# Two-layer MoE and attention kernel: later norms in the second layer's FFN, more unread products, and down products of rounded parts in units 14 to 17

## Chip, cores and metric

The kernel runs on the 8 cores of one Trainium2 chip. Each core works on its own part of the batch and exchanges nothing with the others. The time is the device time of the slowest core, in microseconds (us). TensorE (PE) multiplies, VectorE (DVE), ScalarE (ACT) and GpSimd (POOL) work on elements, SyncE (SP) issues most DMAs. TensorE's clock has two levels, 1.2 and 2.4 GHz.

## What is computed

The input has 16 sequences of 256 tokens with 128 features. A macaron block of each of two layers adds a mixture-of-experts FFN, an attention and a second FFN to the stream:

```python
x = x + 0.5 * _L0_ffn_ref(_layernorm(x, axis=-1), ...)
x = x + _L0_attn_ref(_layernorm(x, axis=-1), L0_attn_Wqkv, L0_attn_Wout)
x = x + 0.5 * _L0_ffn_ref(_layernorm(x, axis=-1), ...)
x = x + 0.5 * _L1_ffn_ref(_layernorm(x, axis=-1), ...)
x = x + _L1_attn_ref(_layernorm(x, axis=-1), ...)
x = x + 0.5 * _L1_ffn_ref(_layernorm(x, axis=-1), ...)
```

The first layer's FFN has 8 experts of width 512 and a shared one, each `square(relu(x @ w_fc.T)) @ w_proj.T`; the two best experts of a token count, with their softmax weights. Its attention has 16 heads of 64 and a window of 64. The second layer's FFN has 64 experts of width 64 with SiLU and a shared one; the best 8 count, with normalized sigmoids. Its attention has 16 heads of 8 in 4 groups, and a window of 64. All is float32 to the reference's precision.

## The kernel before

Each core holds two sequences, which are called batches here, and goes through six phases: F0, A0, F0, F1, A1, F1 (numbers 0 to 5), each with the first batch and then the second. The stream `x` stays in SBUF as tokens by features, 128 x 256 for a batch.

An FFN phase runs in units. A unit is two 128-wide pieces of hidden width for the 256 tokens of a batch. F0 has 18 units, F1 has 17 (unit 0 half as wide). A unit's up products are made in three products of rounded parts (`three`, lines 1340 to 1342): a float32 operand is split into a high part in fp32r and the rest, `hi` and `lo`, and the product of the two `lo` parts is left out. ScalarE applies the activation (L812). In F0 it squares the result (L820), and the down product of the unit is made in float32 (L1460). In F1, VectorE multiplies by the gate (L1212, L1215); units 7 to 15 (`WHOLE`) have float32 down products (L1462), the others split the hidden values (`hi` by ScalarE, L828, `lo` by VectorE, L1159, or POOL, L684) and make three products. Down products run `LAG` = 5 units behind the up products.

In F0, an expert gets its tokens already multiplied by their gates: `xe` (by ScalarE, L790, and POOL, L674) is turned on TensorE (`turn_xe`, L1392), split into `xehi` (L802) and `xelo` (L1152), and used for a pair of experts, four units. In F1 the gates are turned (`turn_cw`, L1399 and L1404), and spread over the partitions by products (L1563) for the first units, by DMA for the rest.

Beneath the units, `prepare` of each engine does the norm, router and gates of the item that comes next, at fixed units: statistics (`stats`, L1015), normalized tokens (`xn`, L1029), their turn on TensorE (`turn_xn`, L1352), the split (`xthi` L754, `xtlo` L1035), router products (`route`, L1373 and L1374), then gate steps, whose units `GATE_DVE` lists. An attention phase runs 16 heads and a tail of 7 steps: scores (L1679, L1681), masks and maxima (L1244), exponentials (L911), division (L735), the turn of the probabilities (L1690), values (L1713, L1715) and, at the end, the output product `y` (L1656). The tail also has the norm and router of the next FFN's first batch, at steps `A_STATS` and so on. The add of `y` to `x` (L1273) is made later, beneath the first units of the next FFN.

At the start, while weights arrive, `keep_warm` (L1347) runs products whose result nobody reads. Weights that have to be split arrive in pieces: SP's DMA into a stage buffer, `hi` by POOL (L654) or ScalarE (L856), `lo` by VectorE (L1004).

There is no scheduler: every engine takes its instructions in the order in which they are written, with semaphore waits in between. What stands ahead in an engine's queue holds up what stands behind.

## Time and profile before

| | us |
|---|---|
| median of 3 runs | 393.74 (393.47 to 393.79) |
| the profiled execution | 393.52 |
| its span (slowest core, core 7) | 391.7 |
| spans of the eight cores | 389.0 to 391.7 |
| TensorE busy on core 7 | 367.4 (94%) |
| ScalarE / VectorE / POOL busy | 270.3 / 218.3 / 109.0 |

The profile is of one execution; all rows are of core 7 where they don't name another. The span is from the first to the last instruction of a core. A row of a timeline gives the start, the time until its end, the engine, line and operation, the written and the read tile, the shape, and how many like ones in a row it groups (x14). In brackets stands the idle time of the engine ahead of it and what ended it. Products are pipelined, so they overlap: the distance of two starts is what one costs. The granted clock of a stretch (PEclk) is a share of full speed.

### The profile page before, as it was taken

The page shows a single profiled execution, that of the slowest core. Times are in us where ns is not written, and L with a number is a line of the kernel's source. Part 1 is how long each engine was busy: PE and PEld are TensorE (multiplying, and loading weights), DVE is VectorE, ACT ScalarE, POOL GpSimd, SP SyncE. Part 2 cuts the span into 40 slices and gives each one's busy share as a digit, 9 for nine tenths or more (in the row PEclk, how much of TensorE's full clock was granted, in tenths as well). Part 3 has the DMA queues.
Part 4 walks back from the last instruction along what each step waited for, and adds up shares of the span by engine and source line. Part 5 has one row for each costly group of instructions (what it writes and reads, how often), then busy time and mean ns, then how long its engine had stood idle before and what let it go on. Part 6 is the DMA issues. An engine that isn't in the chain of part 4 may idle for free.

```text
span 391.7 us, 7831 instructions; the slowest of 8 cores (389.0 to 391.7 us)
## 1 busy us (share of the span) xinstructions
PE 367.4 (94%) x2612; PEld 316.7 (81%) x2612; DVE 218.3 (56%) x775; ACT 270.3 (69%) x667; POOL 109.0 (28%) x217
## 2 busy tenths in 40 slices
PE   7899999999999888999999899899799989799996
PEld 5799989976777578998999899898476657799995
DVE  4443142056565734343563986944978765876852
ACT  2697887577876548888887566544879776665641
POOL 2722130024434433361300400210757650100100
PEclk9999999999999999999999999999799989999999
DMA  6992013000000000342043643420000000720620
GB/s 166 310 247 79 0 52 110 2 2 2 1 3 2 1 2 14 109 122 81 22 89 95 161 82 87 116 74 3 0 3 2 2 1 8 190 80 11 186 95 13
DMA packets 16666, 25.69 MB, mean 66 GB/s; under 512 B 2193, under 2 KB 7826, under 8 KB 16626
## 3 DMA queue, kind: packets, MB, share of 16 engines
q1 hardware_dynamic: 16626, 25.19, 23.8%
q8 instruction: 21, 0.34, 0.4%
q14 instruction: 19, 0.16, 0.1%
HBM read 24.66 MB, written 0.52 MB: 64 GB/s over the span
## 4 chain that ended last, share of the span: by engine, by line
PE 77%; DVE 10%; ACT 5%; issue 5%; POOL 2%; DMA 1%; DVEq 0%; ACTq 0%; POOLq 0%
PE bank L1460 15%; PE bank L1340 11%; PE bank L1341 10%; PE bank L1342 10%; PE bank L1462 8%; PE bank L1690 4%; PE bank L1713 4%; PE bank L1656 3%; PE bank L1679 2%; DVE masked L1244 2%; DVE h_f L1215 2%; PE bank L1392 2%; PE bank L1681 2%; DVE xn L1029 2%; ACT probs L911 2%
## 5 line engine op out<-in xcount | busy, mean ns | idle before, releaser
L812 ACT ACTIVATE r_f<-bank 128x512 f32<-128x512 f32 (+1 forms) x140 | 81.9, 587 | 39.0 <-PE bank L1342 37.2
L1460 PE MATMUL bank<-h,w0d 128*128 128x256 f32 x288 | 74.2, 380 | 0.4 <-ACT acc_sb L762 0.4
L911 ACT ACTIVATE probs<-masked,negmax 128x128 f32<-128x128 f32 (+1 forms) x128 | 53.5, 421 | 19.4 <-DVE negmax L1244 18.9
L735 POOL TENSOR_SCALAR probs<-probs,rsums 128x128 f32<-128x128 f32 (+1 forms) x128 | 50.7, 410 | 44.2 <-DVE rsums L1258 43.9
L1244 DVE CUSTOM_DVE_ANT_0 masked<-bank,consts 128x128 f32<-128x128 f32 (+1 forms) x128 | 36.0, 319 | 48.4 <-PE bank L1681 47.7
L1460 PEld LDWEIGHTS bank<-h,w0d 128*128 128x128 f32 x288 | 49.4, 190 | 4.6 <-ACT h L820 0.7
L1340 PE MATMUL bank<-xehi,w0hi 128*128 128x256 f32 x128 | 46.0, 359 | 1.4 <-DVE xelo L1152 1.4
L820 ACT ACTIVATE h<-r_f 128x512 f32<-128x512 f32 x72 | 45.4, 632 | 1.8
L659 POOL TENSOR_TENSOR rstd<-var,nhalf 128x2 f32<-128x2 f32 x12 | 10.5, 872 | 125.2 <-DVE var L1024 125.1
L1340 PE MATMUL bank<-xthi,w1hi 128*128 128x256 f32 x132 | 43.9, 332 | 0.0
L1341 PE MATMUL bank<-xtlo,w1hi 128*128 128x256 f32 x132 | 37.2, 282 | 0.0
L1342 PE MATMUL bank<-xthi,w1lo 128*128 128x256 f32 x132 | 37.2, 282 | 0.0
L1462 PE MATMUL bank<-h,w1d 128*128 128x256 f32 x144 | 36.1, 380 | 0.0
L1341 PE MATMUL bank<-xelo,w0hi 128*128 128x256 f32 x128 | 36.0, 282 | 0.0
L1342 PE MATMUL bank<-xehi,w0lo 128*128 128x256 f32 x128 | 35.9, 281 | 0.0
L1212 DVE TENSOR_TENSOR h<-spread,r_f 128x512 f32<-128x512 f32 x36 | 26.2, 741 | 15.7 <-ACT r_f L812 15.6
L1690 PE MATMUL bank<-consts,probs 128*128 128x128 f32 x192 | 33.0, 293 | 1.8 <-POOL probs L735 1.3
L828 ACT ACTIVATE hhi<-h_f 128x512 fp32r<-128x512 f32 (+1 forms) x32 | 19.3, 604 | 15.6 <-DVE h_f L1215 9.4
L1690 PEld LDWEIGHTS bank<-consts,probs 128*128 128x128 f32 x192 | 21.8, 146 | 8.5 <-issue 4.3
L1254 DVE COPY pt<-bank 128x384 f32<-128x384 f32 x49 | 26.4, 538 | 1.5 <-PE bank L1690 1.4
L1462 PEld LDWEIGHTS bank<-h,w1d 128*128 128x128 f32 x144 | 25.2, 190 | 2.5
L1152 DVE TENSOR_TENSOR xelo<-bank,xehi 128x512 fp32r<-128x512 f32 x16 | 11.0, 687 | 28.4 <-ACT xehi L802 28.4
(161 smaller groups left out, 862.3 us busy)
## 6 DMA issues: line engine op xcount, KB each, us to landing
spread<-rows SPq DMA_DIRECT2D x40, 256.0 KB, 4.9
stage<-in_w SPq DMA_DIRECT2D x16, 384.0 KB, 3.9
w0d<-in_w0d SPq DMA_DIRECT2D x6, 384.0 KB, 8.7
stage<-in_wqkv SPq DMA_DIRECT2D x4, 384.0 KB, 10.6
w1d<-in_w SPq DMA_DIRECT2D x9, 128.0 KB, 4.1
wout<-in_wout SPq DMA_DIRECT2D x1, 512.0 KB, 8.4
sel<-in_sel SPq DMA_DIRECT2D x1, 384.0 KB, 10.0
stage<-in_wa SPq DMA_DIRECT2D x1, 384.0 KB, 4.5
```

The source lines that it names most:

```text
L735: ins = nc.gpsimd.tensor_scalar(p, p, rsums[:, u % PR, t:t + 1], 1.0, ALU.mult, ALU.mult)
L812: nc.scalar.activation(r_f[:, g % RR, 0:n], bank[g % UPB][:, 0:n], func).then_inc(act_made.by(g), 1)
L820: nc.scalar.activation(h0[:, g % RING, :], r_f[:, g % RR, :], ACT.Square).then_inc(h_made.by(g), 1)
L911: ins = nc.scalar.activation(dst, src, ACT.Exp, bias=negmax[:, u % PR, t:t + 1], scale=-1.0, accum_out=sums[:, u % PR, t:t + 1])
L1244: ins = nc.vector.tensor_tensor_reduce(out=MASKEDS[a.kind][:, u % MASKED_BUFS, cols], in0=bank[u % 2][:, cols], in1=mask[:, cols], scale=- ...
L1254: nc.vector.tensor_copy(PTS[PHASES[ph]][:, u % 4, :], bank[2 + u % 2][:, 0:384]).then_inc(pt_by_dve.sem, 1)
L1340: nc.tensor.matmul(o, whi, vhi, start=start, stop=False)
L1341: nc.tensor.matmul(o, whi, vlo, start=False, stop=False)
L1342: return nc.tensor.matmul(o, wlo, vhi, start=False, stop=stop)
L1460: mm = nc.tensor.matmul(acc_of(it), w0d[:, ch, :], h0[:, s % RING, cols], start=start, stop=stop)
L1462: mm = nc.tensor.matmul(acc_of(it), w1d[:, ch, P:2 * P], h0[:, s % RING, cols], start=start, stop=stop)
L1690: mm = nc.tensor.transpose(bank[2 + u % 2][:, c * P:(c + 1) * P], PROBS[PHASES[ph]][:, u % PR, c * P:(c + 1) * P], ident)
```

## The change

Six things are changed.

1. In F0, units 14 to 17 (`SPLIT0`) make their down products in three products of rounded parts. ScalarE's square goes to a float32 buffer, POOL rounds it (`hi`), VectorE subtracts (`lo`). The weights of these units come in two pieces through the stage buffers and are split there, and the last down DMA falls away.
2. In F1, `turn_xn`, the split, `route` and the gate steps of the next item run one unit later (`xtlo` at unit 10, `route` at 11), and A1's first early job too.
3. In the attention tails the statistics are at step 12 instead of 13, `xn` at 14 instead of 15. `turn_xn` stays at 16.
4. In F1, VectorE's add of the attention's output is at unit 2 instead of 3.
5. The first pair's `xe` at the start is made by VectorE instead of POOL. In phase 2, the first pair's `turn_xe` stands at the end of A0, ahead of the output products, and ScalarE's half of its input ahead of a relu there.
6. Unread products: 22 at the start instead of 14, 8 instead of 4 behind `turn_xn`, 12 behind unit 0, and 12 instead of 6 behind unit 1.

The diff, cut to its core:

```diff
 Y_UNITS = {"F0": (0, 0, 0), "F1": (1, 2)}
+Y_ADD = {"F0": 1, "F1": 2}
 MASKED = -1e30
...
 DOWN0 = 6
+SPLIT0 = 14
...
         return dict(act="act", h="dve", hi="act", lo="pool" if c in POOL_LO else "dve")
+    if c >= SPLIT0:
+        return dict(act="act", h="act", hi="pool", lo="dve")
     return dict(act="act", h="act")
...
     (0, "QK", 2, 0), (3, "QK", 3, 0), (8, "QK", 0, 1), (9, "V", 0, 1), (12, "QK", 1, 1), (15, "V", 1, 1)],
-    early=(10, 12, 13, 14), add_step=2)
+    early=(11, 12, 13, 14), add_step=2)
 ATTENTION = {"A0": A0, "A1": A1}
...
-ACC_OUT, TURN_ACC, X_ADD, XN, XT_LO = LAG - 1, LAG, LAG, LAG + 2, LAG + 4
-RSTD, TURN_XN, XT_HI = {"F0": LAG + 1, "F1": LAG}, {"F0": LAG + 4, "F1": LAG + 3}, {"F0": LAG + 4, "F1": LAG + 3}
-ROUTE = {"F0": LAG + 6, "F1": LAG + 5}
+ACC_OUT, TURN_ACC, X_ADD, XN = LAG - 1, LAG, LAG, LAG + 2
+RSTD, TURN_XN, XT_HI = {"F0": LAG + 1, "F1": LAG}, {"F0": LAG + 4, "F1": LAG + 4}, {"F0": LAG + 4, "F1": LAG + 4}
+XT_LO = {"F0": LAG + 4, "F1": LAG + 5}
+ROUTE = {"F0": LAG + 6, "F1": LAG + 6}
 TURN_XE = {0: 0, 3: 1, 6: 2, 10: 3}
 GATED_X = ((0, 0), (1, 1), (3, 2), (7, 3))
-A_STATS, A_RSTD, A_XN, A_XT, A_ROUTE = 13, 13, 15, 16, 17
+A_STATS, A_RSTD, A_XN, A_XT, A_ROUTE = 12, 12, 14, 16, 17
 A_UPS = {"A0": (18, 20), "A1": (18, 20, 21)}
 A_ACTS = (20, 22)
-GATE_ACT = {("F0", "F0"): 12, ("F0", "F1"): 12, ("F1", "F1"): 11, ("A0", "F0"): 18, ("A1", "F1"): 17}
+GATE_ACT = {("F0", "F0"): 12, ("F0", "F1"): 12, ("F1", "F1"): 12, ("A0", "F0"): 18, ("A1", "F1"): 17}
 GATE_SQRT = {("F0", "F0"): 13, ("A0", "F0"): 19}
 GATE_DVE = {
     ("F0", "F0"): {11: (1, 2), 12: (3, 4, 5), 13: (6, 7, 8), 14: (9,)},
     ("F0", "F1"): {11: (1, 2), 12: (3, 4), 13: (5, 6, 7, 8), 14: (9, 10, 11), 15: (12, 13, 14, 15)},
-    ("F1", "F1"): {11: (1, 2, 3), 12: (4, 5, 6, 7), 13: (8, 9, 10, 11), 14: (12, 13, 14, 15)},
+    ("F1", "F1"): {12: (1, 2, 3), 13: (4, 5, 6, 7), 14: (8, 9, 10, 11), 15: (12, 13, 14, 15)},
     ("A0", "F0"): {17: (1, 2), 18: (3, 4, 5), 19: (6, 7, 8), 20: (9,)},
...
         w0lo = place("w0lo", [P, NC0, P], F32R, r)
+        w0dhi = nc.alloc_sbuf_tensor_at("w0dhi", [P, NC0, D], F32R, offset=r["byte"])
         w0d = place("w0d", [P, NC0, D], F32, r)
+        w0dlo = place("w0dlo", [P, NC0 - 2 * SPLIT0, D], F32R, r)
         r = region_b()
...
+        def last_lo(g):
+
+            return max((b for b in range(g % HR, g, HR) if "lo" in TAKES[b]), default=None)
+
         def pt_made(ph, it, u):
...
         P0 = add_pieces(w0_in, flat(w0hi), flat(w0lo), UP0, lambda n: (0, 0, -1 if n < 3 else max(1, 3 * n - 10)))
+        P0D = add_pieces(w0d_in[:, 2 * SPLIT0 * D:], flat(w0dhi)[:, 2 * SPLIT0 * D:], flat(w0dlo), even((NC0 - 2 * SPLIT0) * D),
+                         lambda n: (0, 0, 9 + 2 * n))
         PA0 = add_pieces(wqkv_in, wqkv_hi[:], wqkv_lo[:], even(3 * HEADS * DH0), lambda n: (0, 1, 3 + 3 * n))
...
                 piece_in(i)
-                down_in(i - 2)
-            down_in(5)
+                if i - 2 < len(dma_down):
+                    down_in(i - 2)
+            for i in range(*P0D):
+                piece_in(i)
             sp.dma_start(consts[:, P + E0:P + E0 + 320], const_in[:, P + E0:P + E0 + 320]).then_inc(dma_const, 16)
             sp.dma_start(wout[:], wout_in.rearrange("(c p) d -> p c d", p=P)).then_inc(dma_const, 16)
             sp.dma_start(ident_b[:], sel_in[:, 2048:2176]).then_inc(dma_const, 16)
             sp.dma_start(e_bias[:], bias1_in.rearrange("(a e) -> a e", a=1).broadcast_to([P, E1])).then_inc(dma_const, 16)
             sp.dma_start(sel[:], sel_in[0:96, 0:2048].rearrange("p (c k) -> p c k", c=16)).then_inc(dma_const, 16)
-            for i in range(P0[1], len(pieces)):
+            for i in range(P0D[1], len(pieces)):
                 piece_in(i)
...
-                if q == 0:
+                if (ph, it, q) == (0, 0, 0):
+                    return
+                if q == 0 or (ph, it, q) == (0, 0, 1):
                     pool.wait_ge(gate_dve.sem, gate_dve.at(ph, it, gate_dve.per["F0"]))
...
                 h, hi, lo = h_f[:, g % HR, 0:n], hhi[:, g % RING, 0:n], hlo[:, g % RING, 0:n]
+                if TAKES[g].get("hi") == "pool":
+                    pool.wait_ge(*h_made.at(g))
+                    pool.wait_ge(down_done.sem, down_done.at(ph, it, c + 1 - RING))
+                    nc.gpsimd.tensor_scalar(hi, h, 1.0, 1.0, ALU.mult, ALU.mult).then_inc(hi_made.by(g), 1)
                 if TAKES[g].get("lo") == "pool":
...
-                if down_done.past(ph, it, c + 1 - RING):
+                h = h0[:, g % RING, :]
+                if c >= SPLIT0:
+                    h = h_f[:, g % HR, :]
+                    before = last_lo(g)
+                    if before is not None:
+                        act.wait_ge(*lo_made.at(before))
+                elif down_done.past(ph, it, c + 1 - RING):
                     act.wait_ge(down_done.sem, down_done.at(ph, it, c + 1 - RING))
-                nc.scalar.activation(h0[:, g % RING, :], r_f[:, g % RR, :], ACT.Square).then_inc(h_made.by(g), 1)
+                nc.scalar.activation(h, r_f[:, g % RR, :], ACT.Square).then_inc(h_made.by(g), 1)
...
                         act_of(ph, it, c, ACT.Relu)
-                    if (ph, it, c) == (2, 0, 0):
-                        gated_x(ph, it, 0)
                     if c in TURN_XE and (ph, it, c) != (0, 0, 0):
...
                         o_out(ph, a, out_of[0], out_of[1] // a.group)
+                    if (ph, it, u) == (1, 1, HEADS + O_LAG - 1):
+                        gated_x(ph + 1, 0, 0)
                     if it and u in A_ACTS:
...
                     dve.wait_ge(gate_sqrt.sem, gate_sqrt.at(ph, it, 1))
+
+                    if xe_turned.past(ph, 0, 0):
+                        dve.wait_ge(xe_turned.sem, xe_turned.at(ph, 0, 0))
                 if step.past(ph, it, k - 1):
...
                 prv, nxt = preceding(ph, it), following(ph, it)
-                if c == Y_UNITS[PHASES[ph]][-1] + 1 and prv and not is_ffn(prv):
+                if c == Y_ADD[PHASES[ph]] and prv and not is_ffn(prv):
                     y_of(prv[0], ATTENTION[PHASES[prv[0]]], 1)
...
                         xn_of(*nxt)
-                    if c == XT_LO:
+                    if c == XT_LO[PHASES[ph]]:
                         xt_lo_of(*nxt, MISC)
...
                         xe_lo_of(ph, it, TURN_XE[c - 1])
+                    if c - 1 >= SPLIT0:
+                        lo_of(ph, it, c - 1)
+                lo_of(ph, it, NU0 - 1)
                 tail(ph, it)
...
                     piece_lo(1)
+            dve.wait_ge(gate_dve.sem, gate_dve.at(0, 0, gate_dve.per["F0"]))
+            for j in range(BT):
+                ins = nc.vector.tensor_scalar(xe[:, 0, 0, j, :], xn[:, 0, j, :], gate[:, 0, j, 0:1], None, ALU.mult)
+            ins.then_inc(xe_first, 1)
             piece_lo(2)
...
             def turn_xe(ph, it, q):
-                pe.wait_ge(xe_ready.sem, xe_ready.at(ph, it, q + 1))
+                if (ph, it, q) == (0, 0, 0):
+                    pe.wait_ge(xe_first, 1)
+                else:
+                    pe.wait_ge(xe_ready.sem, xe_ready.at(ph, it, q + 1) - 1)
                 pe.wait_ge(xe_by_act.sem, xe_by_act.at(ph, it, q + 1))
...
                     pe.wait_ge(dma_w1d, 16 * len(WHOLE))
-                if (ph, it) == (0, 0) and 2 * c % DOWN0 == 0:
+                if (ph, it) == (0, 0) and c < SPLIT0 and 2 * c % DOWN0 == 0:
                     pe.wait_ge(dma_down[2 * c // DOWN0], 16)
+                if (ph, it) == (0, 0) and c >= SPLIT0:
+                    pe.wait_ge(w_lo, P0D[0] + ((2 * (c - SPLIT0) + 2) * D - 1) // PIECE + 1)
                 if c == 0:
...
                     start, stop = c == 0 and n == 0, c == UNITS[kind] - 1 and n == len(chunks) - 1
-                    if kind == "F0":
+                    if kind == "F0" and c >= SPLIT0:
+                        mm = three(acc_of(it), w0dhi[:, ch, :], w0dlo[:, ch - 2 * SPLIT0, :], hhi[:, s % RING, cols],
+                                   hlo[:, s % RING, cols], start=start, stop=stop)
+                    elif kind == "F0":
                         mm = nc.tensor.matmul(acc_of(it), w0d[:, ch, :], h0[:, s % RING, cols], start=start, stop=stop)
...
                     last_y(ph, it, c)
-                    if c in TURN_XE and (ph, it, c) != (0, 0, 0):
+                    if c in TURN_XE and (it, c) != (0, 0):
                         turn_xe(ph, it, TURN_XE[c])
                     if (ph, it, c) == (0, 0, 1):
-                        keep_warm(6)
+                        keep_warm(12)
                         turn_xe(ph, it, 0)
                         keep_warm(8)
+                    if (ph, it, c) == (0, 0, 0):
+                        keep_warm(12)
                     lagged_down(ph, it, c)
...
                         up_of_tokens(ph + 1, 0, A_UPS[a.kind].index(u))
+                if (ph, it) == (1, 1):
+                    turn_xe(ph + 1, 0, 0)
             pe.wait_ge(warm_made, 1)
-            keep_warm(14)
+            keep_warm(22)
             pe.wait_ge(dma_ident, 16)
             turn_xn(0, 0, MISC)
-            keep_warm(4)
+            keep_warm(8)
             pe.wait_ge(router_split, 4)
```

On TensorE at the start, between unit 0 and the first expert pair, this stood before (`w0hi` and `w0lo` are the parts of the up weights, `warm` is read by the unread products):

```order
L1340 MATMUL bank<-xthi,w0hi 128x256
L1341 MATMUL bank<-xtlo,w0hi 128x256
L1342 MATMUL bank<-xthi,w0lo 128x256
L1340 MATMUL bank<-xthi,w0hi 128x256
L1341 MATMUL bank<-xtlo,w0hi 128x256
L1342 MATMUL bank<-xthi,w0lo 128x256
L1347 MATMUL bank<-warm 128x256 x6
L1392 MATMUL bank<-consts,xe 128x128 x4
L1347 MATMUL bank<-warm 128x256 x8
```

Now:

```order
L1386 MATMUL bank<-warm 128x256 x12
L1379 MATMUL bank<-xthi,w0hi 128x256
L1380 MATMUL bank<-xtlo,w0hi 128x256
L1381 MATMUL bank<-xthi,w0lo 128x256
L1379 MATMUL bank<-xthi,w0hi 128x256
L1380 MATMUL bank<-xtlo,w0hi 128x256
L1381 MATMUL bank<-xthi,w0lo 128x256
L1386 MATMUL bank<-warm 128x256 x12
L1434 MATMUL bank<-consts,xe 128x128 x4
L1386 MATMUL bank<-warm 128x256 x8
```

Twelve unread products stand ahead of unit 1, and twelve instead of six between it and `turn_xe`.

On VectorE in the tail of A0, from a copy of a head's turned probabilities (`pt`) on, this stood before (`masked` and `negmax` are a mask and its maxima):

```order
L1254 COPY pt_105<-bank 128x384
L1273 TENSOR_TENSOR x<-bank,x 128x256
L1244 ISA masked_114,negmax<-bank,consts 128x128
L1244 ISA negmax 128x1
L1244 ISA masked_114,negmax<-bank,consts 128x192
L1244 ISA negmax 128x1
L1258 RECIPROCAL rsums<-sums 128x2
L1254 COPY pt_105<-bank 128x384
L1015 BN_STATS stats<-x 128x6 x2
L1020 BN_AGGR mv<-stats 128x2 x2
L1024 TENSOR_SCALAR var<-mv 128x2
L1244 ISA masked_114,negmax<-bank,consts 128x128
```

Now:

```order
L1289 COPY pt_107<-bank 128x384
L1308 TENSOR_TENSOR x<-bank,x 128x256
L1044 BN_STATS stats<-x 128x6 x2
L1049 BN_AGGR mv<-stats 128x2 x2
L1053 TENSOR_SCALAR var<-mv 128x2
L1279 ISA masked_116,negmax<-bank,consts 128x128
L1279 ISA negmax 128x1
L1279 ISA masked_116,negmax<-bank,consts 128x192
L1279 ISA negmax 128x1
L1293 RECIPROCAL rsums<-sums 128x2
L1289 COPY pt_107<-bank 128x384
L1279 ISA masked_116,negmax<-bank,consts 128x128
```

The three instructions of the statistics have moved from behind the next head's masks, reciprocals and copy to ahead of them.

On TensorE from the last values of A0 to the first pair of F0, before:

```order
L1713 MATMUL bank<-pt_105,v_111 64x256 x2
L1715 MATMUL bank<-pt_105,v_111 64x128 x2
L1656 MATMUL bank<-wout,ot_112 128x128 x16
L1392 MATMUL bank<-consts,xe 128x128 x4
L1340 MATMUL bank<-xehi,w0hi 128x256
L1341 MATMUL bank<-xelo,w0hi 128x256
L1342 MATMUL bank<-xehi,w0lo 128x256
```

Now:

```order
L1762 MATMUL bank<-pt_107,v_113 64x256 x2
L1764 MATMUL bank<-pt_107,v_113 64x128 x2
L1434 MATMUL bank<-consts,xe 128x128 x4
L1705 MATMUL bank<-wout,ot_114 128x128 x16
L1379 MATMUL bank<-xehi,w0hi 128x256
L1380 MATMUL bank<-xelo,w0hi 128x256
L1381 MATMUL bank<-xehi,w0lo 128x256
```

The four transposes of `xe` stand ahead of the output products instead of behind them.

## Rows read from the trace of the kernel before

**Rows 1.** The page, part 4: the chain that ended last, by engine.
```profile
PE 77%; DVE 10%; ACT 5%; issue 5%; POOL 2%; DMA 1%; DVEq 0%; ACTq 0%; POOLq 0%
```

**Rows 2.** TensorE's waits: line waited for, us in total, times, longest.
```profile
PE bank L1352 <- DVE xn L1029: 7.0, 6, 1.5
```

**Rows 3.** Timeline of TensorE, the start: start, us, instruction, [idle <-releaser].
```profile
1.18 3.17 PE L1347 MATMUL bank<-warm 128*128 128x256 bf16 x14 [1.18 <-DVE g_top L1309]
...
11.13 0.58 PE L1340 MATMUL bank<-xthi,w0hi 128*128 128x256 f32 x1 [1.47 <-DVE w0lo L1004]
...
13.88 1.06 PE L1392 MATMUL bank<-consts,xe 128*128 128x128 f32 x4
```

**Rows 4.** Timeline of TensorE: two units of F0, and a unit of F1.
```profile
48.18 0.47 PE L1340 MATMUL bank<-xehi,w0hi 128*128 128x256 f32 x1
...
49.76 0.47 PE L1340 MATMUL bank<-xehi,w0hi 128*128 128x256 f32 x1
...
51.02 0.89 PE L1460 MATMUL bank<-h,w0d 128*128 128x256 f32 x3 [0.19 <-ACT acc_sb L762]
...
223.75 0.28 PE L1340 MATMUL bank<-hhi,w1hi 128*128 128x256 f32 x1
...
225.17 0.28 PE L1340 MATMUL bank<-hhi,w1hi 128*128 128x256 f32 x1
```

**Rows 5.** Timeline of TensorE on core 0, behind turn_xn.
```profile
5.80 0.60 PE L1347 MATMUL bank<-warm 128*128 128x256 bf16 x4
```

**Rows 6.** Groups by form, POOL: instruction xcount | busy us, mean ns.
```profile
L727 POOL TENSOR_SCALAR qk_h<-qk_v 128x512 fp32r<-128x512 f32 x8 | 4.9, 618 | 22.7 <-ACT qk_v L931 22.7
```

**Rows 7.** Timeline of POOL, the start.
```profile
11.95 1.35 POOL L674 TENSOR_SCALAR xe<-xn,gate 128x128 f32<-128x128 f32 x2 [0.31 <-DVE gate L1086]
```

**Rows 8.** Timeline of TensorE and VectorE, the tail of A0.
```profile
133.01 0.49 PE L1679 MATMUL bank<-qk 64*128 64x128 f32 x4 [0.49 <-DVE negmax L1244]
...
137.64 0.49 PE L1690 MATMUL bank<-consts,probs 128*128 128x128 f32 x3
...
133.31 0.48 DVE L1015 BATCH_NORM_STATS2 stats<-x 128x6 f32<-128x128 f32 x2
...
134.11 0.17 DVE L1024 TENSOR_SCALAR var<-mv 128x2 f32<-128x2 f32 x1
```

**Rows 9.** Timeline of TensorE, ScalarE and VectorE, from A0 to F0.
```profile
144.22 3.81 PE L1656 MATMUL bank<-wout,ot 128*128 128x128 f32 x32 [0.81 <-ACT ot L952]
...
149.88 0.38 PE L1340 MATMUL bank<-xehi,w0hi 128*128 128x256 f32 x1 [1.41 <-DVE xelo L1152]
...
144.45 0.69 ACT L790 ACTIVATE xe<-xn,gate 128x128 f32<-128x128 f32 x2
...
148.07 0.42 DVE L1273 TENSOR_TENSOR x<-bank,x 128x256 f32<-128x256 f32 x1 [5.32 <-PE bank L1656]
...
149.13 0.69 DVE L1152 TENSOR_TENSOR xelo<-bank,xehi 128x512 fp32r<-128x512 f32 x1 [0.64 <-ACT xehi L802]
```

**Rows 10.** Timeline of TensorE and VectorE, the first F1.
```profile
222.79 0.41 PE L1352 MATMUL bank<-consts,xn 128*128 128x128 f32 x2 [1.19 <-DVE xn L1029]
...
236.03 0.38 PE L1399 MATMUL bank<-consts,e_rep 128*64 128x128 f32 x2
...
252.19 0.41 PE L1352 MATMUL bank<-consts,xn 128*128 128x128 f32 x2 [1.02 <-DVE xn L1029]
...
225.67 0.94 DVE L1004 TENSOR_TENSOR wa_lo<-stage,wa_hi 128x768 fp32r<-128x768 f32 x1
```

**Rows 11.** Timeline of TensorE, the last F1, first batch.
```profile
335.39 0.39 PE L1563 MATMUL bank<-cwt,sel 96*128 96x256 bf16 x2 [1.11 <-DVE x L1273]
...
343.36 0.41 PE L1352 MATMUL bank<-consts,xn 128*128 128x128 f32 x2 [1.52 <-DVE xn L1029]
```

**Rows 12.** Stretches: us; busy of PE, PEld, DVE, ACT, POOL; PEclk, DMA, GB/s.
```profile
278.00:287.00 9.00, 7.50 (x42) 5.36 (x44) 7.36 (x39) 6.04 (x25) 5.43 (x14) 0.62 0.00 0
...
319.00:324.00 5.00, 4.29 (x24) 3.12 (x25) 2.26 (x8) 3.18 (x8) 2.03 (x6) 0.66 0.00 0
```

More of the change, by code:

```diff
@@ L424, in build @@
         dma_stage = [sem(f"dma_stage{i}") for i in range(STAGES)]
-        dma_down = [sem(f"dma_down{i}") for i in range(NC0 // DOWN0)]
+        dma_down = [sem(f"dma_down{i}") for i in range((2 * SPLIT0 + DOWN0 - 1) // DOWN0)]
         dma_w1d = sem("dma_w1d")
@@ L430, in build @@
         warm_made = sem("warm_made")
+        xe_first = sem("xe_first")
         router_split = sem("router_split")
@@ L461, in build @@
         h_made = Made("h", {"act": sem("h_by_act"), "dve": sem("h_by_dve")})
-        hi_made = Made("hi", {"act": sem("hi_by_act")})
+        hi_made = Made("hi", {"act": sem("hi_by_act"), "pool": sem("hi_by_pool")})
         lo_made = Made("lo", {"dve": sem("lo_by_dve"), "pool": sem("lo_by_pool")})
@@ L577, in down_in @@
             def down_in(i):
-                sp.dma_start(w0d[:, DOWN0 * i:DOWN0 * i + DOWN0, :].rearrange("p c k -> p (c k)"),
-                             w0d_in[:, DOWN0 * D * i:DOWN0 * D * (i + 1)]).then_inc(dma_down[i], 16)
+                last = min(DOWN0 * i + DOWN0, 2 * SPLIT0)
+                sp.dma_start(w0d[:, DOWN0 * i:last, :].rearrange("p c k -> p (c k)"),
+                             w0d_in[:, DOWN0 * D * i:D * last]).then_inc(dma_down[i], 16)
             for i in range(3):
@@ L1203, in mult_of @@
                 else:
-                    before = max((b for b in range(g % HR, g, HR) if "lo" in TAKES[b]), default=None)
+                    before = last_lo(g)
                     if before is not None:
```

## The prediction

> **What bounds the kernel now.** I read the chain of waits first: 77% of the span is TensorE's own work and 10% VectorE's [rows 1]. So what counts is where TensorE stands idle, where it runs below its full clock, and how many products it makes. The table of waits by releaser comes next. Its largest entry is the turn of the normalized input (`turn_xn`), which waits six times for VectorE's `xn`, 7.0 us in all [rows 2]: at the start, in both attention tails and in three places of F1. Then I read the timeline at each place that the diff touches.
>
> At the start the clock is the limit. Fourteen unread products take 3.17 us, 0.226 each [rows 3], where twelve products of F1 take 1.42 us (223.75 to 225.17), 0.118 each [rows 4]. On core 0, the four unread products behind `turn_xn` take 0.60 us from 5.80 [rows 5]: that core has the upper level after the same fourteen products. Core 7 is still at the lower one at 13.88, where four transposes take 1.06 us [rows 3]. Within F0 the reader sees little idle time: a unit takes 1.58 us (48.18 to 49.76), TensorE's own pace, but for the 0.19 us that it waits for ScalarE's copy of the sums at 51.02 [rows 4].
>
> The times below are core 7's, the slowest. Its execution took 393.52 us for a span of 391.7, so 1.8 us lie around the span, and I keep them. The median of the runs, 393.74, is 0.22 us more; I subtract from 393.52.
>
> **Units 14 to 17 of F0.** A unit with fp32 down products takes 1.58 us; a unit of F1 with as many products, all of rounded parts, takes 1.42 [rows 4]. I use 0.155 us a unit, and there are 16 such units (four, two batches, two F0 phases). Rounding adds a POOL instruction like the one of 0.618 us [rows 6] and a VectorE subtraction of as many elements. I cost both at nothing: down products run five units, some 7 us, behind the up products. Without that cover the two in a row, each at POOL's price, 1.24 us, would still be shorter than a unit. The square that feeds them stays on ScalarE. For the second batch of each F0 phase TensorE sets the pace: 8 x 0.155 = 1.24. The first batch's last four downs run beneath the second batch's first units, where ScalarE already holds TensorE up (51.02). Of those 4 x 0.155 = 0.62 I take 0.18 each time, 0.36 in all. Term: **-1.6**; bounds -2.5 (all 16 in full) and 0 (ScalarE or POOL takes it all).
>
> The Trainium skill, "FP8 and Floating Point Precision" (TensorE Precision Notes), says that true FP32 makes 4 passes. By it two such products are 8 passes against 6, and at 0.118 the unit would gain 0.24 and the term would be some 0.8 us larger. The rows show 0.16, and they decide.
>
> **The start.** Thirty more unread products are 6.8 us at the lower level and 3.5 at the upper. Eight of them stand before `turn_xn`, where TensorE was idle for most of 4.35 to 5.5; four stand behind it, in the wait for the split; twelve are to fill the 1.47 us wait for `w0lo` before 11.13 [rows 3]; six more stand before `turn_xe`. I expect that with 22 products in a row core 7 reaches the upper level about where core 0 has it now, and that it holds since the gap before 11.13 is filled. Then unit 1's six products end at 11.13 + 6 x 0.118 = 11.84 and twelve unread ones at 13.26. The first pair's `xe` no longer waits for POOL's two instructions, 1.35 us from 11.95 [rows 7]; even at that price VectorE's are done by 13.3. So `turn_xe` starts at 13.26 and not 13.88, and its four transposes take half the time, 0.4 less: **-1.0**. Bounds: -1.6 (if `xe` alone set the start) and +2.6 (the lower level throughout: 18 further products between unit 0 and `turn_xe`, 4.1 us, less the 1.47 of idle time).
>
> **The attention tails.** The stats move ahead of head 13's mask, and `xn` from step 15 to 14. In A0's tail the three instructions of the stats take 0.97 us (133.31 to 134.28), and TensorE's scores at 133.01 already waited 0.49 for VectorE's `negmax` [rows 8]. Now they wait about 1.0 longer. `xn` comes some 0.8 sooner and `turn_xn` finds it ready. But what stands behind `turn_xn`, the turn of probabilities at 137.64, needs a reciprocal of VectorE that is now queued behind `xn` and one more mask. I get 138.1 for it: **+0.45**. A1's tail has the same order, so **+0.45** again, +0.9 in both. Bounds for each: -1.05 (the wait for `xn` goes and nothing takes its place) and +1.0 (the stats in full).
>
> **From A0 to F0.** `turn_xe` moves ahead of the 32 output products, which began at 144.22. It needs ScalarE's half of the gated input, 0.69 us; that began at 144.45 behind a relu [rows 9], and now goes ahead of the relu, so it ends near 144.7. With some 0.5 us of transposes the output products begin at 145.16. Their add began 3.85 us after them (148.07), now at 149.0; it takes 0.42, and `xelo`, 0.69, is queued behind it on VectorE. The first pair starts at 150.1 where it now starts at 149.88 [rows 9]: **+0.2**. Bounds -0.7 (`xelo` gets ahead) and +0.5. The 1.41 us wait there has only changed its cause.
>
> **F1's norms one unit later.** At 222.79, 252.19 and 343.36 TensorE waits 1.19, 1.02 and 1.52 us for `xn` [rows 10, 11]. A unit is 1.42, so with `turn_xn` one unit later most of each goes. What is late next? In phase 3's first batch a piece of `wa_lo` takes 0.94 us of VectorE at 225.67, and it is now queued ahead of `xtlo`. The router's products wait for that, the gates end near 236.1, and the turn of the gates that stands at 236.03 waits for them [rows 10]. The gain is spent there: **+0.1**; bounds -1.2 and +0.4. In its second batch no piece stands in the way: **-1.0**; bounds -1.0 and 0. In the last phase's first batch TensorE reaches `turn_xn` 1.42 later than now, about when `xn` is done, and I leave 0.2 of the 1.52: **-1.3**; bounds -1.5 and 0.
>
> **The attention's last add.** VectorE's add after A1 frees the bank that the spread products need; they wait 1.11 us for it at 335.39 [rows 11]. One unit sooner it is out of their way: **-1.1**; bounds -1.1 and 0.
>
> **Sum.** -1.6 - 1.0 + 0.9 + 0.2 + 0.1 - 1.0 - 1.3 - 1.1 = -4.8, so 393.5 - 4.8 = **388.7 us**.
>
> **The rivals.** *The clock holds in one more place.* In 278 to 287 us the granted clock averages 0.62 and in 319 to 324 it is 0.66 [rows 12], so 9 x 0.38 = 3.4 and 5 x 0.34 = 1.7 us are lost. The second spell begins as TensorE stands idle in A1's tail. If `turn_xn` no longer waits there, some 1.5 come back: 387.2. Against it, a new wait stands right behind. Chance 0.14.
>
> *Earlier norms pay in full.* Each tail gives -1.05 and not +0.45: 388.7 - 3.0 = 385.7. For it speaks that the wait for `xn` is the longest of the tail; against it, that scores already wait for VectorE's masks [rows 8]. Chance 0.11.
>
> *The rounding takes the units' gain.* Without that term: 388.7 + 1.6 = 390.3. Chance 0.10.
>
> *Unread products in the way.* The lower level stays through the start, +2.6 and not -1.0: 392.3. For it speaks that core 7 stayed low after fourteen. Chance 0.10.
>
> *Slower.* The scores of A0's tail wait 1.5 us, the turn behind `turn_xn` another one, and at the boundary TensorE is idle for 1.3 us twice. If the clock falls at both places, where it holds now, at the price of the spell of 278 to 287 each, it is 388.7 + 6.8 = 395.5. One spell gives 392.1, so it decides from the second on. Chance 0.09.
>
> *The change doesn't do what it says.* Each wait only moves by a unit and keeps its length: 393.5. Chance 0.04.
>
> The Trainium skill, "SBUF — State Buffer" (Who interferes with whom), says that a VectorE instruction with two SBUF inputs and a GpSimd instruction that reads SBUF exclude each other. By it, POOL's rounding beside VectorE's subtractions would lengthen both, which is the third rival, 390.3. One place of the trace is in line with it: POOL's two `xe` of 128x128 take 1.35 us, where one of 128x512 took 0.618 [rows 6, 7].
>
> **How the numbers follow.** The forecast, 388.7, has 0.42. The range reaches from 385.3 to 392.4: it holds the forecast with the bounds of its terms, as far as these don't all fall on one side, and the first four rivals. It leaves out the slower case, the unchanged one and a part of the ends, 2 in 10. A measurement of this kernel can tell about 0.2%, 0.8 us, from no change. Faster by more than that are the forecast and four rivals, 0.42 + 0.14 + 0.11 + 0.10 + 0.10 = 0.87, less a little for the one at 392.3: 0.86. Within it: 0.05. Slower: 0.09.
>
> **What would show it.** On core 7: unread products at 0.118 before 8 us, and `turn_xe` of the first pair near 13.3; units 14 to 17 in 1.42; scores in both tails that wait about 1.0 longer and a `turn_xn` that doesn't wait; the first pair of the second F0 about 0.2 later against the end of A0; no waits at `turn_xn` in F1 and none for the add. It is wrong if granted clocks below 1 appear at 130 to 150 us, if none appear at 315 to 325, if unread products still take 0.21 us after 8 us, or if down products wait for POOL.

## The result and the profile after

The changed kernel takes 388.39 us (median of 4 runs, 388.17 to 388.82), the kernel before 393.76 us (393.47 to 393.95) on the same chip: a ratio of 0.9865, 95% interval 0.9848 to 0.9883, so it is faster by 5.4 us. The forecast was 388.7, range 385.3 to 392.4.

The page of the changed kernel, its slowest core (core 0): span, busy time, granted clock in tenths by fortieth of the span, and the chain that ended last.

```profile
span 386.9 us, 8008 instructions; the slowest of 8 cores (384.7 to 386.9 us)
...
PE 365.2 (94%) x2674; PEld 316.5 (82%) x2674; DVE 231.5 (60%) x795; ACT 269.7 (70%) x667; POOL 123.5 (32%) x233
...
PEclk9999999999999999999999999999779999999999
...
PE 67%; DVE 11%; issue 11%; ACT 7%; POOL 4%; DVEq 0%; ACTq 0%; POOLq 0%
```

VectorE and POOL carry more (218.3 and 109.0 us before), the chain runs less over TensorE than in [rows 1]. TensorE's waits on that core, by line and releaser: us in all, times, longest.

```profile
PE bank L1728 <- DVE negmax L1279: 6.0, 7, 1.7
PE bank L1379 <- DVE xelo L1184: 2.1, 3, 1.1
PE bank L1434 <- POOL xe L693: 1.3, 1, 1.3
PE bank L1739 <- ACT pt L927: 1.2, 1, 1.2
...
PE bank L1391 <- DVE xn L1058: 0.4, 1, 0.4
```

The wait at `turn_xn` (now L1391) has fallen from 7.0 us [rows 2] to 0.4. The wait of the scores (L1728) for VectorE's masks is now the largest, 6.0. It was 4.0 before, on core 7:

```profile
PE bank L1679 <- DVE negmax L1244: 4.0, 6, 1.8
```

The places below are compared on core 7 before and after; its span fell from 391.7 to 386.1.

TensorE at the start, which answers to [rows 3]:

```profile
1.18 4.88 PE L1386 MATMUL bank<-warm 128*128 128x256 bf16 x22 [1.18 <-DVE g_top L1344]
...
9.08 1.48 PE L1386 MATMUL bank<-warm 128*128 128x256 bf16 x12
...
13.25 0.63 PE L1434 MATMUL bank<-consts,xe 128*128 128x128 f32 x4
...
15.61 0.36 PE L1379 MATMUL bank<-xehi,w0hi 128*128 128x256 f32 x1 [0.85 <-DVE xelo L1184]
```

Twenty-two products take 4.88 us, 0.21 each, the lower level of the clock, but the twelve behind unit 0 take 1.48, the upper one. `turn_xe` starts at 13.25 and not 13.88. From 7 to 16 us the granted clock is 1.00 on all eight cores.

TensorE in A0's tail and up to the second F0, which answers to [rows 8, 9]:

```profile
132.36 0.49 PE L1728 MATMUL bank<-qk 64*128 64x128 f32 x4 [1.54 <-DVE negmax L1279]
...
135.19 0.38 PE L1391 MATMUL bank<-consts,xn 128*128 128x128 f32 x2
136.31 0.55 PE L1739 MATMUL bank<-consts,probs 128*128 128x128 f32 x3 [0.74 <-POOL probs L758]
...
143.50 0.63 PE L1434 MATMUL bank<-consts,xe 128*128 128x128 f32 x4 [1.35 <-POOL xe L693]
143.97 3.74 PE L1705 MATMUL bank<-wout,ot 128*128 128x128 f32 x32
148.82 0.38 PE L1379 MATMUL bank<-xehi,w0hi 128*128 128x256 f32 x1 [1.11 <-DVE xelo L1184]
```

In A1's tail this stood before:

```profile
319.71 0.43 PE L1352 MATMUL bank<-consts,xn 128*128 128x128 f32 x2 [1.05 <-DVE xn L1029]
```

And now:

```profile
313.57 0.33 PE L1728 MATMUL bank<-qk 32*128 32x128 f32 x2 [1.02 <-DVE negmax L1279]
...
316.31 0.38 PE L1391 MATMUL bank<-consts,xn 128*128 128x128 f32 x2
317.92 0.52 PE L1739 MATMUL bank<-consts,probs 128*128 128x128 f32 x3 [1.22 <-ACT pt L927]
```

`turn_xn` waits in neither tail. The wait stands before it, at the scores (in A0 1.54 where it was 0.49, in A1 1.02), and behind it, at the next turn of probabilities (0.74 and 1.22). The clock of both tails and of A1's first steps, core 7 (columns as in [rows 12]):

```profile
130.00:150.00 20.00, 15.23 (x130) 12.21 (x130) 9.36 (x47) 10.89 (x34) 9.55 (x22) 1.00 0.00 1
275.00:286.00 11.00, 9.25 (x60) 6.49 (x60) 8.29 (x44) 8.26 (x33) 6.85 (x15) 0.69 0.01 1
310.00:325.00 15.00, 12.65 (x107) 8.88 (x105) 11.01 (x56) 10.82 (x29) 5.25 (x13) 1.00 0.00 1
```

The spell of 319 to 324 us [rows 12] is gone; the one at the start of A1 has stayed. On core 0 the granted clock of 275 to 286 us is 0.54: its spell is the longest of the eight, and its A1 is the longest too.

### The profile page after: what moved, and what is told of

It reads as the page before. It is cut to its first block, busy times and chain, and to the rows that moved or that the text cites. A ratio compares the mean times of both kernels' runs of the same rounds, so it can differ in the third digit from the quotient of the medians.

```text
span 386.9 us, 8008 instructions; the slowest of 8 cores (384.7 to 386.9 us)
## 1 busy us (share of the span) xinstructions
PE 365.2 (94%) x2674; PEld 316.5 (82%) x2674; DVE 231.5 (60%) x795; ACT 269.7 (70%) x667; POOL 123.5 (32%) x233
## 4 chain that ended last, share of the span: by engine, by line
PE 67%; DVE 11%; issue 11%; ACT 7%; POOL 4%; DVEq 0%; ACTq 0%; POOLq 0%
PE bank L1379 10%; PE bank L1507 10%; PE bank L1380 9%; PE bank L1381 9%; PE bank L1509 6%; PE bank L1739 4%; PE bank L1762 3%; PE bank L1705 3%; PE bank L1728 2%; ACT probs L938 2%; DVE masked L1279 2%; PE bank L1730 2%; PE bank L1386 2%; PE bank L1612 1%; DVE h L1247 1%
## 5 line engine op out<-in xcount | busy, mean ns | idle before, releaser
L1507 PE MATMUL bank<-h,w0d 128*128 128x256 f32 x224 | 57.8, 380 | 1.0 <-ACT acc_sb L785 1.0
L1379 PE MATMUL bank<-xehi,w0hi 128*128 128x256 f32 x128 | 44.6, 348 | 2.1 <-DVE xelo L1184 2.1
L1191 DVE TENSOR_TENSOR hlo<-h_f,hhi 128x512 fp32r<-128x512 f32 (+1 forms) x44 | 30.7, 699 | 19.0 <-POOL hhi L704 16.9
L1507 PEld LDWEIGHTS bank<-h,w0d 128*128 128x128 f32 x224 | 38.4, 190 | 4.2 <-ACT h L849 1.3
L849 ACT ACTIVATE h<-r_f 128x512 f32<-128x512 f32 x56 | 35.3, 632 | 1.3
L1379 PEld LDWEIGHTS bank<-xehi,w0hi 128*128 128x128 f32 x128 | 24.2, 189 | 3.8 <-DVE xelo L1184 1.9
```

Of the source, the lines that this page charges most:

```text
L849: nc.scalar.activation(h, r_f[:, g % RR, :], ACT.Square).then_inc(h_made.by(g), 1)
L1191: nc.vector.tensor_tensor(hlo[:, g % RING, 0:n], h_f[:, g % HR, 0:n], hhi[:, g % RING, 0:n].bitcast(F32), ALU.subtract).then_inc(lo_made.b ...
L1379: nc.tensor.matmul(o, whi, vhi, start=start, stop=False)
L1507: mm = nc.tensor.matmul(acc_of(it), w0d[:, ch, :], h0[:, s % RING, cols], start=start, stop=stop)
```

## The experiments

Each run is compared with its own runs of the kernel before. Where a stretch is given, it is between two starts of TensorE, such as two turns of the norm; these agree between cores and runs within some 0.03 us wherever the clock is the same, and so tell more than the whole time does. The start is an exception (up to 1 us between the cores of the changed kernel), and so is A1's first part (0.4 us between cores at one clock).

**The down products of units 14 to 17 in float32 again.**

```diff
-SPLIT0 = 14
+SPLIT0 = 18
...
```

> The changed kernel with the down products of units 14 to 17 of F0 in float32 again, all else as changed. My theory: the rounded parts gain 0.87 us in the first F0 and 0.62 at its second batch's end in the second F0, and lose 0.35 there in the first batch, where VectorE's subtractions and POOL's rounding stand in each other's way ahead of xelo. Net 1.1: 389.5 us, with the segment from the norm's turn of the second batch to the next one in phase 2 back at 31.48 us from 31.83. Rival: rounding takes all that the passes give, 388.4, and that segment stays.

389.65 us (389.55 to 390.03), ratio 0.9908 (0.9894 to 0.9921). In the first F0 the two stretches behind the second batch's `turn_xn` got longer by 0.30 and 0.56 (each to the next turn of the norm), the units beneath the first F1 by 0.60, and the stretch in phase 2, between the same turns as the first of these, went back from 31.83 to 31.48. That makes 1.11 us for this part, and shows that the rounded parts themselves bring the loss of 0.35 in phase 2.

**F1's norm one unit earlier again.**

```diff
...
-RSTD, TURN_XN, XT_HI = {"F0": LAG + 1, "F1": LAG}, {"F0": LAG + 4, "F1": LAG + 4}, {"F0": LAG + 4, "F1": LAG + 4}
+RSTD, TURN_XN, XT_HI = {"F0": LAG + 1, "F1": LAG}, {"F0": LAG + 4, "F1": LAG + 3}, {"F0": LAG + 4, "F1": LAG + 3}
...
-ROUTE = {"F0": LAG + 6, "F1": LAG + 6}
+ROUTE = {"F0": LAG + 6, "F1": LAG + 5}
...
```

> The changed kernel with F1's turn of the norm, split, router, gates and A1's first early job one unit earlier, as before the change. My theory: the waits for xn in F1's units come back where nothing else took their place, in phase 3's second batch (1.2 us) and in phase 5's first (1.1), and nothing in phase 3's first: 390.6 us. Rival: what stands behind would have waited anyway (gates, sigmoid table), so that under 0.5 us comes back: 388.4 to 388.9.

390.66 us (390.02 to 391.13), ratio 0.993 (0.9916 to 0.9943). From phase 3's second turn of gates to A1 1.17 us came back, in the last phase 1.21, and in phase 3's first batch nothing (it took 0.15 less). Together that is 2.23, and the whole time rose by 2.27.

**The attention norms at their old steps.**

```diff
-A_STATS, A_RSTD, A_XN, A_XT, A_ROUTE = 12, 12, 14, 16, 17
+A_STATS, A_RSTD, A_XN, A_XT, A_ROUTE = 13, 13, 15, 16, 17
```

> The changed kernel with the attention tails' statistics, rstd and xn at steps 13, 13 and 15 again. My theory: the change costs 0.46 us in A0's tail and 0.72 in A1's as long as the clock holds, and in A1's tail it saves the 1.56 us of a clock spell on the cores that have one. So here scores 14 wait 0.5 and not 1.5 us, turn_xn waits 1.05 again, and the clock falls again in A1's tail on some cores: 388.2 if the slowest core is one of these, 387.2 if not. Rival: earlier norms pay by themselves, and 389.5 or more without them.

388.19 us (387.58 to 388.45), ratio 0.9865 (0.9849 to 0.988): no difference that the whole time shows. A0's tail and what follows got shorter by 0.42. In A1 the stretch from head 8's scores to the turn of the gates took 21.23 us on seven cores, where the changed kernel takes 21.95, but 22.79 on core 1, where the clock fell. TensorE on that core, with its clock behind the wait:

```profile
314.34 0.55 PE L1739 MATMUL bank<-consts,probs 128*128 128x128 f32 x3 [0.62 <-POOL probs L758]
315.93 0.51 PE L1391 MATMUL bank<-consts,xn 128*128 128x128 f32 x2 [1.05 <-DVE xn L1058]
316.24 0.85 PE L1739 MATMUL bank<-consts,probs 128*128 128x128 f32 x3
```

```profile
316.00:320.00 4.00, 4.00 (x22) 2.80 (x23) 1.21 (x4) 2.16 (x3) 1.49 (x4) 0.57 0.00 0
```

So the order itself costs 0.42 and 0.72 us; what it saves is the spell of 1.56 us (22.79 less 21.23), on the cores that have it.

**The unread products of before.**

```diff
-                        keep_warm(12)
+                        keep_warm(6)
                         turn_xe(ph, it, 0)
                         keep_warm(8)
-                    if (ph, it, c) == (0, 0, 0):
-                        keep_warm(12)
...
-            keep_warm(22)
+            keep_warm(14)
             pe.wait_ge(dma_ident, 16)
             turn_xn(0, 0, MISC)
-            keep_warm(8)
+            keep_warm(4)
```

> The changed kernel with the unread products of before (14, 4, none, 6, 8). My theory: core 7 and most others reach the upper clock only at 15 to 17 us, the first expert pair comes 0.8 to 1.5 us later: 389.4 us. Rival: the first pair's xe, made by VectorE, gives the gain at the start alone: 388.4, and unread products are worth nothing. Second rival: they stood in the way, 388.0.

389.79 us, ratio 0.9908 (0.9893 to 0.9922). The first pair starts at 15.80 us (median of the cores) where it is 14.97 with them and 16.36 before the change. So the unread products are worth some 0.8 us; the other 0.6 is put down to VectorE's `xe`, by difference, as no run undoes it alone. Both are rough, since single cores of one execution lie 1 to 1.8 us apart here (14.57 to 15.61, 14.71 to 16.52 and 15.30 to 16.50). On core 7 four transposes of `turn_xe` took 1.06 us from 13.17, the lower level, as in [rows 3].

**F1's add at unit 3.**

```diff
-Y_ADD = {"F0": 1, "F1": 2}
+Y_ADD = {"F0": 1, "F1": 3}
```

> The changed kernel with F1's add of the attention's output at unit 3 again. My theory: the spread products wait 1.1 us for their bank again, 389.4 us, with the segment from the third turn of the gates to the next norm's turn back at 14.2 us from 13.2. Rival: the norm one unit later has a wait of 0.36 us left that takes some of it, and VectorE is as full as TensorE there, so that 0.4 us or less comes back: 388.4 to 388.8.

389.34 us (388.86 to 389.83), ratio 0.9896 (0.9882 to 0.991). The stretch went from 13.22 back to 14.24, all others stayed.

**`turn_xe` behind the output products.**

```diff
...
-                    if c in TURN_XE and (it, c) != (0, 0):
+                    if c in TURN_XE and (ph, it, c) != (0, 0, 0):
...
-                if (ph, it) == (1, 1):
-                    turn_xe(ph + 1, 0, 0)
```

> The changed kernel with the first pair's turn_xe behind the output products again, and ScalarE's half of its input behind the relu, as before the change. My theory: the move costs 0.2 us, since the output products begin later and xelo is queued behind their add: 388.2 us, with the first pair of the second F0 0.2 us sooner after A0's last norm turn and the wait for xelo back at 1.4 us. Rival: the move gains what it seems to hide, the transposes and one of the splits, 0.5 to 1.0 us: 388.9 to 389.4.

388.71 us (387.85 to 389.17), ratio 0.9878 (0.9862 to 0.9895): the whole time can't tell. The stretch from A0's last norm turn to the first pair fell from 13.62 to 13.43, 0.19 us, on all cores. So in the changed kernel the move costs the 0.2 us that was expected.

**Statistics at 13, `xn` at 14.**

```diff
-A_STATS, A_RSTD, A_XN, A_XT, A_ROUTE = 12, 12, 14, 16, 17
+A_STATS, A_RSTD, A_XN, A_XT, A_ROUTE = 13, 13, 14, 16, 17
```

> The changed kernel with the statistics of the attention tails at step 13 again, but xn still at 14. My theory: what costs is the statistics ahead of head 13's masks, 1.0 us on the scores behind; what the earlier xn gains stays, if rstd is there in time. A0's tail gets shorter by 0.4 to 0.9 us and A1's by 0.7 or more where the clock holds: 387.2 us. Rival: xn ahead of mask 15 costs as much as statistics ahead of mask 13, since both only change the order on a full VectorE: 388.4.

394.75 us (394.0 to 394.95), ratio 1.0031 (1.0019 to 1.0044): slower than the kernel before, where 387.2 had been expected. VectorE and TensorE in A0's tail, core 0:

```profile
134.44 0.60 DVE L1058 TENSOR_SCALAR xn<-x,mv,rstd 128x128 f32<-128x128 f32 x2 [1.11 <-POOL rstd L676]
```

```profile
133.80 0.55 PE L1739 MATMUL bank<-consts,probs 128*128 128x128 f32 x3 [0.37 <-POOL probs L758]
135.19 0.41 PE L1391 MATMUL bank<-consts,xn 128*128 128x128 f32 x2 [0.85 <-DVE xn L1058]
136.53 0.89 PE L1739 MATMUL bank<-consts,probs 128*128 128x128 f32 x3 [0.93 <-POOL probs L758]
```

```profile
137.00:143.00 6.00, 6.00 (x30) 4.44 (x31) 2.17 (x16) 2.01 (x6) 1.71 (x4) 0.50 0.00 0
```

`rstd` comes from POOL too late (its input `var` is there at 132.27, but a division from 132.97 on stands ahead of it in POOL's queue, and it ends at 134.41), and `xn`, waiting for it, holds up head 15's masks behind it on VectorE. TensorE stands idle three times with little between, and then works at half clock, here and in A1's tail. Six of the eight cores show the fall in A0's tail, all of them in A1's. The clock makes the larger part of the loss: from A0's first norm turn to the first pair of the second F0 it is 62.44 us with `xn` at 15, 63.4 here on the two cores without a fall, and 65.0 to 66.5 on the others. My theory had named the condition, "if rstd is there in time", and had not worked it out.

**Unread products in A1's first steps.** Does the idle time there bring the clock down? In the changed kernel, on core 0:

```profile
276.69 0.47 PE L1728 MATMUL bank<-qk 32*128 32x128 f32 x2 [1.75 <-DVE negmax L1279]
```

The products go to a bank that is free until head 8's values.

```diff
+A1_WARM = {4: 4, 6: 13}
...
+                        if (ph, it) == (4, 0) and u in A1_WARM:
+                            pe.wait_ge(x_added.sem, x_added.at(ph - 1, 1, 1))
+                            keep_warm(A1_WARM[u], TAIL)
                         scores_of(ph, a, it, u, 2)
```

> The changed kernel with 17 more unread products in A1's first steps, 4 ahead of the scores of head 4 and 13 ahead of those of head 6, where TensorE waits 0.56 and 1.75 us for VectorE's masks. My theory: the clock falls at 275 to 278 us because of that idle stretch; with it filled the spell of 3.4 to 10.2 us goes, which stretches the first part of A1 by 1 to 3 us depending on the core, and the slowest cores, which have the longest spells, gain most: 386.4 us. Rival: the products of 32 rows and the waits around them bring the clock down anyway, later: 388.4, or up to 0.4 us more where the unread products stand in the way.

386.49 us (386.27 to 386.67), ratio 0.9824 (0.981 to 0.9837). The spans of the cores now lie between 383.8 and 384.8. Core 0 of this run, TensorE at the place and the clock of the stretch:

```profile
274.58 1.58 PE L1387 MATMUL bank<-warm 128*128 128x256 bf16 x13
276.49 0.33 PE L1729 MATMUL bank<-qk 32*128 32x128 f32 x2 [0.33 <-DVE negmax L1280]
```

```profile
270.00:286.00 16.00, 14.45 (x120) 10.32 (x120) 12.99 (x72) 13.93 (x58) 10.34 (x24) 1.00 0.00 1
```

No core's clock falls any more, though the short waits around the place have stayed. So it was the idle stretch, and here unread products that fit into a wait pay.

**Three more edits on top.** The late attention norms again; the second F0's add at unit 2, behind `xelo`; and the first batch's last subtraction behind the next batch's first `xelo`.

```diff
-Y_ADD = {"F0": 1, "F1": 2}
+Y_ADD = {"F0": 2, "F1": 2}
...
-A_STATS, A_RSTD, A_XN, A_XT, A_ROUTE = 12, 12, 14, 16, 17
+A_STATS, A_RSTD, A_XN, A_XT, A_ROUTE = 13, 13, 15, 16, 17
...
+                    if it and c == 1:
+                        lo_of(ph, 0, NU0 - 1)
                     if c - 1 >= SPLIT0:
                         lo_of(ph, it, c - 1)
-                lo_of(ph, it, NU0 - 1)
+                if it:
+                    lo_of(ph, it, NU0 - 1)
```

> The kernel with 17 more unread products in A1 (the run before), and three more edits: the attention tails' statistics, rstd and xn at steps 13, 13 and 15 again; the second F0's add of the output products at unit 2, behind the first pair's xelo; and the first batch's last subtraction of rounded parts in F0 behind the next batch's first xelo. My theory, from 386.5: A0's tail 0.42 less, the first pair of the second F0 0.4 sooner, phase 2's first batch 0.3 less as xelo no longer waits behind that subtraction, A1's tail 0.7 less on cores where the clock holds there and 0.8 more where it falls. So 384.7 us, or 386.1 if the slowest core has the fall. Rival: what waits behind VectorE's queue in phase 2 waits for ScalarE anyway and the 0.35 of phase 2 stays, and the late norms cost as much as they give: 386.1 to 386.5 with the clock held.

384.63 us (384.29 to 384.81), ratio 0.9778 (0.9764 to 0.9791). Four cores have the spell in A1's tail again, the slowest among them, and still the time is that of my theory's better case, since two of the edits gave more than I had put down. The add at unit 2 gave 1.36 and not 0.4: from A0's first norm turn to the first pair it is 61.08, where it was 62.44 with late norms alone. Phase 2's stretch fell from 31.84 to 31.19, by 0.65 and not 0.3, as short as in the first F0: VectorE's queue was the cause of the loss there.

**Eight unread products ahead of `turn_xn` in A1's tail.**

```diff
+                    if (ph, it, u) == (4, 1, A_XT):
+                        pe.wait_ge(masked_ready.sem, masked_ready.at(ph, it + 1, 0))
+                        keep_warm(8, 0)
```

> The same, and 8 unread products in A1's tail ahead of turn_xn, where TensorE waits about 1.05 us for xn with the late norms. My theory: they hold the clock there on every core: 384.7 us, granted clock 1.00 on all eight cores, and a tail of A1 as short as on the cores without a fall. Rival: TensorE reaches turn_xn later through them, and the tail gets longer by what doesn't fit: 385.0 to 385.5.

383.10 us (382.87 to 383.29), ratio 0.974 (0.9726 to 0.9753), and no fall in any core. TensorE on core 7, where 0.17 us of the wait are left:

```profile
311.16 1.04 PE L1390 MATMUL bank<-warm 128*128 128x256 bf16 x8
312.37 0.41 PE L1395 MATMUL bank<-consts,xn 128*128 128x128 f32 x2 [0.17 <-DVE xn L1059]
```

From head 8's scores to the turn of the gates it is 21.22 us on every core, as where the clock held without them, so the products cost nothing. The time is 1.6 below the expected one, of which 1.3 are what the two edits of the run before gave beyond their forecasts. This is the best of all, 5.3 us below the changed kernel.

**The same without late norms and tail products.**

> The same without the late norms and without the products in the tail: the changed kernel's steps 12, 12 and 14, the 17 unread products in A1's first steps, the add at unit 2 and xelo first. Against the kernel with these and the late norms it shows what the earlier attention norms cost with the clock held. My theory: 1.1 us in the two tails, 385.8 us against 384.7. Rival: nothing, the same time within 0.3 us.

384.46 us (384.40 to 384.52), ratio 0.9775 (0.9761 to 0.9788). The time was 1.3 below the expected one, for the same two edits: 1.36 us and not 0.4, 0.65 and not 0.3. With the add at unit 2 the first pair starts right behind the output products, as TensorE of this run shows.

```profile
143.63 3.74 PE L1709 MATMUL bank<-wout,ot 128*128 128x128 f32 x32
147.12 0.37 PE L1383 MATMUL bank<-xehi,w0hi 128*128 128x256 f32 x1
```

Against the run before it, with the clock held in both, it takes 1.36 us more: 0.42 between A0's norm turns and the first pair and 0.72 in A1's tail are the early attention norms', 1.14 as expected; the rest lies outside of the tails and was not traced.

The three runs also show what the early norms do to the clock. Over all their executions, with the spell at A1's start gone, the mean granted clock of a core is 0.996 or less in 13 of 32 cases (four executions of eight cores) with the late norms, in none of 32 with the late norms and the eight products, and in none of 40 with the early norms.

## Why the prediction was right, point by point

The forecast of 388.7 against 388.39 rests on terms of which most came out and two missed, one on each side. On core 7:

| term | predicted | measured | from |
|---|---|---|---|
| units 14 to 17 | -1.6 | -1.10 | four stretches; 1.11 by undoing it |
| start | -1.0 | -0.84 | first pair 16.45 to 15.61 |
| A0's tail and the boundary | +0.65 | +0.65 | A0's first norm turn to the first pair |
| phase 3, first batch | +0.1 | +0.15 | units' 0.60 taken out |
| phase 3, second batch | -1.0 | -1.19 | gates' turn to A1 |
| A1's tail | +0.45 | -0.84 | 22.79 to 21.95 |
| add and last phase | -2.4 | -2.23 | gates' turn to gates' turn |
| sum | -4.8 | -5.4 | |

Core 7's span fell by 5.6 in all (the rest is 0.4 less in A1's first steps, and 0.2 more at the end), but it is no longer the slowest. Core 0 is, with the long spell of 275 to 286 us, and its span is 0.8 longer. So the slowest span fell by 4.8, as forecast (the two profiled executions, 393.52 and 388.82, differ by 4.7), and that is luck in part: core 7 gained 0.8 more than the sum, and a longer spell on another core, which the sum does not hold, took as much back.

**The units: the term was mis-sized, -1.6 for -1.10.** The second batches gave 0.55 and 0.60 on core 7, close to the 0.62 that 0.155 a unit makes. The first batch of phase 0 gave 0.30 for 0.18. That of phase 2 lost 0.35 where 0.18 was to be gained. The step that failed is "I cost both at nothing". VectorE, POOL and TensorE in that stretch:

```profile
170.18 1.30 DVE L1191 TENSOR_TENSOR hlo<-h_f,hhi 128x512 fp32r<-128x512 f32 x1 [0.58 <-POOL hhi L704]
172.69 0.69 DVE L1191 TENSOR_TENSOR hlo<-h_f,hhi 128x512 fp32r<-128x512 f32 x1 [1.21 <-POOL hhi L704]
173.30 1.36 DVE L1033 TENSOR_TENSOR w1lo<-stage,w1hi 128x768 fp32r<-128x768 f32 x1
174.59 2.32 DVE L1191 TENSOR_TENSOR hlo<-h_f,hhi 128x512 fp32r<-128x512 f32 x2
176.83 0.68 DVE L1184 TENSOR_TENSOR xelo<-bank,xehi 128x512 fp32r<-128x512 f32 x1
...
172.84 1.02 POOL L704 TENSOR_SCALAR hhi<-h_f 128x512 fp32r<-128x512 f32 x1 [0.19 <-ACT h_f L849]
174.27 0.87 POOL L704 TENSOR_SCALAR hhi<-h_f 128x512 fp32r<-128x512 f32 x1 [0.41 <-ACT h_f L849]
175.11 1.26 POOL L671 TENSOR_SCALAR w1hi<-stage 128x768 fp32r<-128x768 f32 x1
...
177.56 0.38 PE L1379 MATMUL bank<-xehi,w0hi 128*128 128x256 f32 x1 [0.37 <-DVE xelo L1184]
```

The subtractions themselves have five units of time. What was overlooked is `xelo`, queued behind them, which TensorE needs at once: TensorE waits 0.37 us for it at 177.56. A subtraction takes 0.69 us where POOL stands idle (as at 67.65), but 1.30 at 170.18 and 2.32 for two from 174.59 on, where POOL's splitting or rounding had begun ahead of it. At 172.69 the subtraction began first and kept its 0.69, and POOL's rounding beside it took 1.02 for 0.61. A weight piece of 768 took 1.36 for 0.95. The Trainium skill, "SBUF — State Buffer" (Who interferes with whom), says that a VectorE instruction with two SBUF inputs and a GpSimd instruction that reads SBUF contend, as the second input comes through a read interface that both use; the trace agrees with it here, by these durations. The piece and the two subtractions behind it took 1.35 us more than beside an idle POOL, and `xelo` began 1.24 behind the end of `xehi` (175.59), where it followed at once before the change. That the lengthening, and not the number of instructions alone, made it late is an estimate from these rows; no run separates the two. So the third rival's mechanism was there, at a third of its price, and through the queue and not through the units. With `xelo` first the stretch took 31.19.

**The start: right.** `turn_xe` at 13.25 against 13.26 forecast, with four transposes at half the time. Behind it `xehi` stands on ScalarE behind the square of unit 1 (13.62, 0.63 us) and begins 0.28 after the transposes end, where it was 0.04, which accounts for the missing 0.16. In the median of the cores the first pair came 1.39 sooner.

**A0's tail and the boundary: right.** The scores of head 14 wait 1.54 (1.5 forecast), the turn behind `turn_xn` waits 0.74 for POOL's division, which uses the reciprocal, the tail is 0.46 longer, the boundary 0.19. The wait there "has only changed its cause", as forecast: 1.11 us are left, behind the add. What the prediction did not see is that the add can get out of the way, and then the first pair comes 1.36 us sooner.

**A1's tail: the sign was wrong on core 7, and a rival was right.** The order costs even more than forecast, 0.72 for 0.45. But the clock doesn't fall any more, 1.56 us, and that is the first rival, "the clock holds in one more place", priced at 1.5. I had given it 0.14 because "a new wait stands right behind". There is one, of 1.22 us, and the clock holds in spite of it. One of the signs that the prediction set for being wrong, no granted clock below 1 at 315 to 325 us, has come. On cores 0, 3, 4 and 5, where the kernel before had no spell there, the tail is 0.72 longer.

**F1 and the add: right.** Phase 3's first batch gained nothing, as its gates' turn now waits, as core 0's table of waits has it:

```profile
PE bank L1441 <- DVE e_rep L1173: 0.5, 1, 0.5
```

The others gained what their waits had been, but for 0.36 us left at `turn_xn` in the last phase (0.2 forecast). Phase 3's second batch gained 1.19, more than its wait of 1.02 and the bound of 1.0; the 0.17 beyond it was not traced.

The slower rival didn't come in the changed kernel, where the granted clock is 1.00 from 130 to 150 us. With the statistics at 13 and `xn` at 14 the clock did fall at two places, A0's tail and A1's (the rival had A0's tail and the boundary), and the time was 394.75 (the rival's was 395.5).
